# Attention over gathered edges on one core: two of three attention layers reordered into four slots per chunk, with three chunk buffers

### What does this kernel compute?

```
alpha = leaky_relu(a_src[src] + a_dst[dst] (+ a_edge), 0.2)   # (edges, 8)
m     = segment_max(alpha, dst)
ea    = exp(alpha - m[dst])
den   = segment_sum(ea, dst)
out   = segment_sum(xp[src] * (ea / den[dst])[:, :, None], dst)
```

### What was edited?

The chunk buffers (`rows`, `istage`, `places`, `hot`, `lane`, `flag`, `parts`) go from two to three. The body of a chunk becomes four slots of one block. In slot b of chunk c, DVE multiplies block b of chunk c, then adds the sum of block b - 1, and then does one quarter of the chain of chunk c + 1; PE does the matmuls of that quarter, then the sum of block b, then the expansion of block b of chunk c + 2; the score of chunk c + 2 is formed at the end of slot 3. The targets of a chunk are no longer read into one partition and spread by a matmul (`spread`, four in a chunk): the transfer writes them to all 125 partitions, and ACT reads them there. ACT's one-hot matrices are made in place, without the `away` buffers. The factor that rescales `acc` is copied to SBUF (`held`) and applied in slot 0 of the next body. Nothing is changed in layers 0 and 1.

```diff
+    RING = 3
+    LEAD = 2 * B
-        rows = sb("rows", [ROWS, 2, RUN, RW])
-        places = sb("places", [1, 2, RUN, P], BF16)
+        rows = sb("rows", [ROWS, RING, RUN, RW])
+        places = sb("places", [P, RING, RUN * P], BF16)
 ...
             @block.gpsimd
-                        if after(c, 2):
-                            pool_wait(pool, summed, (c - 2) * B + b + 1)
+                        if not known(c, RING):
+                            pool_wait(pool, summed, (c - RING) * B + b + 1)
 ...
             @block.sync
-                    sp.dma_start(places[:, h], places_of[:, bass.ds(c * RUN, RUN), :]).then_inc(loaded[h], 16)
+                    sp.dma_start(places[:, r], targets[:, bass.ds(c * (RUN * P), RUN * P)].to_broadcast([P, RUN * P])).then_inc(loaded[r], 16)
 ...
             @block.tensor
-                def body(c, h):
-                    ...
-                    pe.wait_ge(factored, c + 1)
-                    pe.wait_ge(hotset, c * B + 1)
-                    pe.matmul(factor, hot[0:1, h, 0, :], fade[:, 2], start=True, stop=True).then_inc(spreadf, 1)
-                    for b in range(B):
-                        if not final:
-                            if b < B - 1:
-                                spread(c + 1, 1 - h, b + 1)
-                            expand(c + 1, 1 - h, b, word)
-                        total(c, h, b)
+                def body(c, r, i):
+                    ...
+                    for b in range(B):
+                        if chain and b == 0:
+                            pe.wait_ge(scored, c + 2)
+                            pe.transpose(peak_t, ...).then_inc(turned, 1)
+                        if chain and b == 1:
+                            pe.wait_ge(scanned, c + 2)
+                            pe.transpose(ends_row[:, 0:128], ...)
+                            pe.transpose(ends_row[:, 128:256], ...).then_inc(rowed, 1)
+                        if chain and b == 2:
+                            pe.wait_ge(begun, c + 2)
+                            pe.matmul(starts[:, 0:1], ...)
+                            pe.matmul(starts[:, 1:2], ...).then_inc(colled, 1)
+                        if chain and b == 3:
+                            pe.wait_ge(hotset, (c + 1) * B + 1)
+                            pe.wait_ge(peaked, c + 2)
+                            pe.matmul(factor, hot[0:1, (r + 1) % RING, 0, :], fade[:, 2], start=True, stop=True)
+                            pe.transpose(most_e, most[:], ident[:]).then_inc(returned, 1)
+                        if not known(c, 0):
+                            total(c, r, i, b)
+                        if fresh:
+                            expand(*later(c, r, i, 2), b, word)
 ...
             @block.vector
+                def body(c, r, i):
+                    ...
+                    for b in range(B):
+                        last = block_at(c, r, i, b - 1)
+                        if not known(c, 0):
+                            if b == 0:
+                                dve.wait_ge(weighed, (c + 1) * (2 if own else 1))
+                                ...
+                            message(c, r, i, b)
+                        if chain and b == 3:
+                            dve.wait_ge(returned, e + 1)
+                            ...
+                            dve.tensor_tensor(gap[:, 0], score[:], steps, ALU.subtract).then_inc(gapped, 1)
+                            ...
+                            dve.tensor_copy(held[:], factor).then_inc(holding, 1)
+                        if last:
+                            add(*last, past if b == 0 else now)
+                        if b == 0 and not known(c, 0):
+                            ...
+                            dve.scalar_tensor_tensor(old, held[:]..., 1.0, old, ALU.add, ALU.mult).then_inc(rescaled, 1)
+                        if chain and b == 0:
+                            dve.wait_ge(turned, e + 1)
+                            ...   # scans head and tail
+                        if chain and b == 1:
+                            ...   # wait rowed; lane scans, begins, fade[0]
+                        if chain and b == 2:
+                            ...   # wait colled; scan run; wait faded; fade[2]; scan most
+                    if not ends_at(c, CHUNKS - 2):
+                        assert rate(*later(c, r, i, 2)) == (3 if own else 2)
```

More of the change, by code:

```diff
@@ L1405, in _, with attend_phase @@
                 add(CHUNKS - 1, (CHUNKS - 1) % 2, B - 1, word)
-def attend_phase(nc, con, g, layer, acc, ntab, table, places_of, borders, edge_parts=None):
+def attend_phase(nc, con, g, layer, acc, ntab, table, targets, borders, edge_parts=None):
     own = layer == 2
@@ L1440, in attend_phase @@
         begins = sb("begins", [1, 2, RUN, H])
[L1441 to L1447, removed]
+        lane, flag = sb("lane", [1, RING, 2, H * LANE], BF16), sb("flag", [128, RING, 2, P], BF16)
+        fade, held = sb("fade", [1, 3, H]), sb("held", [P, H])
@@ L1462, in attend_phase @@
[L1462 to L1475, removed]
@@ L1477, in after @@
-        def after(c, n):
-            return not isinstance(c, int) or c >= n
+        starts = ps_t[:, 384:386]
+        factor = ps_t[0:P, 392:392 + H]
+        weight = ps_m[0:P, 0:RUN * H].rearrange("p (s h) -> p s h", h=H)
+        staged, setup, broad, hot_ts, expandset, distant, hotset = (
+            sem(n) for n in ("staged", "setup", "broad", "hot_t", "expanded", "distant", "hot"))
+        scored, turned, scanned, rowed, carried, colled, peaked, returned, fading, faded, factored, gapped, weighed, looped = (
+            sem(n) for n in ("scored", "turned", "scanned", "rowed", "carried", "colled", "peaked", "returned", "fading", "faded",
+                             "factored", "gapped", "weighed", "looped"))
@@ new lines, in attend_phase, with rounds @@
+        mset, summed, added, dv, rescaled, begun, holding = (sem(n) for n in ("mset", "summed", "added", "dve", "rescaled", "begun", "holding"))
+        gathered = [sem(f"gathered{k}") for k in range(RING * B)]
+        loaded, laned, partset = ([sem(f"{n}{k}") for k in range(RING)] for n in ("loaded", "laned", "partset"))
+        def rounds(eng, body):
+            for r in range(RING):
+                body(r, r, 0)
+            with eng.Fori(1, CHUNKS // RING - 1) as i:
+                for r in range(RING):
+                    body(i * RING + r, r, i)
+            for c in range(CHUNKS - RING - 1, CHUNKS):
+                body(c, c % RING, c // RING)
@@ new lines, in spans, with known, ends_at, later @@
+        def spans(eng, body):
+            body(-2, RING - 2, -1)
+            body(-1, RING - 1, -1)
+            rounds(eng, body)
+        def known(c, n):
+            return isinstance(c, int) and c < n
+        def ends_at(c, n):
+            return isinstance(c, int) and c >= n
+        def later(c, r, i, k):
+            return c + k, (r + k) % RING, i + (r + k) // RING
+        def block_at(c, r, i, k):
+            e = later(c, r, i, k // B)
+            return None if known(e[0], 0) or ends_at(e[0], CHUNKS) else (*e, k % B)
@@ L1483, in _, with stage @@
             def _(pool):
-                def stage(c, h):
-                    pool.tensor_copy(istage[:, h], g["srcs"][:, bass.ds(c * RUN, RUN)]).then_inc(staged, 1)
-                def body(c, h):
+                def stage(c, r, i):
+                    if not known(c, RING):
+                        for k in range(B):
+                            pool.wait_ge(gathered[r * B + k], i * (16 * G))
+                        pool.nop(nofuse=True)
+                    pool.tensor_copy(istage[:, r], g["srcs"][:, bass.ds(c * RUN, RUN)]).then_inc(staged, 1)
@@ L1488, in body @@
+                def body(c, r, i):
                     pool_wait(pool, staged, c + 1)
                     for b in range(B):
-                        if after(c, 2):
-                            pool_wait(pool, summed, (c - 2) * B + b + 1)
[L1492 to L1497, removed]
+                        if not known(c, RING):
+                            pool_wait(pool, summed, (c - RING) * B + b + 1)
+                        if b == B - 1 and not ends_at(c, CHUNKS - 1):
+                            stage(*later(c, r, i, 1))
@@ L1498, in body @@
                         for u in range(G):
                             s = b * G + u
[L1500 to L1503, removed]
+                            pool.indirect_dma_start(out=rows[:, r, s, :], out_offset=None, in_=table,
+                                                    in_offset=bass.IndirectOffsetOnAxis(ap=istage[:, r, s:s + 1], axis=0)).then_inc(gathered[r * B + b], 16)
@@ L1521, in turned_hots @@
                     n = c * B + b
-                    k = b % 2
-                    act.wait_ge(spreadset, n + 1)
-                    if b >= 2 or after(c, 1):
+                    if b == 0:
+                        act.wait_ge(loaded[r], i * 16 + 16)
+                    if b >= 2 or not known(c, 1):
```

(121 more changed lines are left out.)

166 lines of the change are left out of this document (75 added, 91 removed).

### What did one profiled run look like?

One profiled execution on the slowest core, in us unless ns is written; L12 is line 12 of the kernel. 1 busy time (PEld: TensorE's weight loads), 2 busy tenths in 40 slices (PEclk: granted clock), 3 DMA queues, 4 the chain that ended last, 5 costly groups with the idle time before them and its releaser, 6 DMA issues. The chain is left out here.

```text
span 4473.2 us, 59364 instructions
## 1 busy us (share of the span) xinstructions
PE 2934.3 (66%) x13774; PEld 2185.9 (49%) x13775; DVE 2317.2 (52%) x5369; ACT 1604.4 (36%) x3613; POOL 1802.5 (40%) x1951
## 2 busy tenths in 40 slices
PE   1322259997276999999993577776771477676771
PEld 0212149996134666666662355554550355554551
DVE  5011026665544777777775245444448344444447
ACT  0000014443013545545551344444441344444441
POOL 5777740000103455445540445544540255555440
PEclk9555579999598999999996666666665666667665
DMA  2000000000224555555540222222221232222220
GB/s 86 1 1 1 1 1 2 2 2 1 64 77 119 160 151 157 155 146 160 154 133 14 81 75 77 77 71 73 74 69 29 74 84 77 77 79 80 74 76 29
DMA packets 205585, 320.51 MB, mean 72 GB/s; under 512 B 101460, under 2 KB 143853, under 8 KB 205262
## 3 DMA queue, kind: packets, MB, share of 16 engines
q0 software_dynamic: 91904, 245.16, 20.0%
q1 hardware_dynamic: 113615, 74.60, 6.3%
HBM read 293.71 MB, written 27.81 MB: 72 GB/s over the span
## 5 line engine op out<-in xcount | busy, mean ns | idle before, releaser
L1500 POOL DMA_INDIRECT t_rows<-table_h,t_istage x896 | 852.3, 951 | 801.2 <-PE t_pso L1597 465.1
L1597 PE MATMUL t_pso<-t_rows,t_hot 125*125 125x272 f32 (+1 forms) x1792 | 665.0, 533 | 15.8 <-DVE t_rows L1711 12.2
L1103 POOL DMA_INDIRECT b_rows<-table_kv,b_istage x448 | 477.6, 1066 | 426.4 <-PE b_pso L1240 303.5
L1597 PEld LDWEIGHTS t_pso<-t_rows,t_hot 125*125 125x125 f32 x1792 | 446.1, 262 | 126.7 <-issue 18.3
L372 POOL DMA_INDIRECT rotation_list<-r_pstage,r_istage x400 | 393.4, 984 | 144.7 <-issue 142.3
L511 ACT COPY r_neu<-r_psn 128x384 f32<-128x384 f32 (+2 forms) x448 | 184.1, 418 | 616.8 <-remote 364.4
L1642 DVE TENSOR_TENSOR acc<-acc,t_pso 125x272 f32 (+1 forms) x448 | 192.9, 431 | 374.1 <-PE t_pso L1597 156.4
L1526 ACT ACTIVATE t_away_t<-t_psb,t_minus 125x500 f32<-125x500 f32 x224 | 151.4, 676 | 638.8 <-PE t_psb L1573 381.8
L534 PE MATMUL r_psn<-r_neu 128*128 128x128 f32 x768 | 164.0, 298 | 310.0 <-issue 170.9
L1583 PEld LDWEIGHTS t_pss<-node_scores,t_hot_t 125*125 125x125 f32 x1792 | 317.7, 265 | 68.3 <-issue 62.7
L1583 PE MATMUL t_pss<-node_scores,t_hot_t 125*125 x1792 | 328.5, 315 | 0.6 <-issue 0.5
(11 more groups left out here) (382 smaller groups left out, 5633.2 us busy)
## 6 DMA issues: line engine op xcount, KB each, us to landing
t_rows<-table_h,t_istage POOLq DMA_INDIRECT x896
b_attr<-in_attr_t SPq DMA_DIRECT2D x224, 62.5 KB
b_places<-targets SPq DMA_DIRECT2D x28, 488.3 KB
b_rows<-table_kv,b_istage POOLq DMA_INDIRECT x448
table_h<-d_stage SPq DMA_DIRECT2D x50, 132.8 KB
rotation_list<-r_pstage,r_istage POOLq DMA_INDIRECT x400
rotation_list<-l_pad SPq DMA_DIRECT2D x1, 4806.0 KB, 14.2
t_flag<-flags SPq DMA_DIRECT2D x56, 62.5 KB
```

The costliest lines, as they stand in the source:

```text
L1103: pool.indirect_dma_start(out=rows[:, h, s, :], out_offset=None, in_=table, in_offset=bass.IndirectOffsetOnAxis(ap=istage[:, h, s:s + 1], ...
L1500: pool.indirect_dma_start(out=rows[:, h, s, :], out_offset=None, in_=table, in_offset=bass.IndirectOffsetOnAxis(ap=istage[:, h, s:s + 1], ...
L1597: mm = pe.matmul(ps_o[b % 2][0:P, at:at + mw], hot[:, h, b * G + u, :], rows[0:P, h, b * G + u, 0:mw], start=u % PAIR == 0, stop=u % PAIR ...
```

### What were the times without the change?

| what | value |
| --- | --- |
| median of 3 runs | 4475.02 us (4474.92 to 4486.66) |
| profiled execution, its own time | 4475.02 us |
| its span in the profile | 4473.2 us |
| PE busy | 2934.3 us, 66% |
| DVE busy | 2317.2 us, 52% |
| POOL busy | 1802.5 us, 40% |
| ACT busy | 1604.4 us, 36% |

### What did the forecast say?

GpSimd was taken as the bound, about 21 us a chunk, plus 1.2 for waits: 22.2, not 30. Over 56 chunks 437 us saved, 30 back for filling: 4475 - 437 + 30 = 4068, rounded to 4080; 4010 to 4210 in 8 of 10 cases.

### What happened to the run time?

The edit saved 3.4% of the run time.

The changed kernel takes 4330.02 us (median of 8 runs, 4316.14 to 4352.27), the kernel before 4486.83 us beside it (8 runs, 4474.92 to 4496.56): a ratio of 0.9657, 95% interval 0.9635 to 0.9679, 157 us less. The profiled execution took 4352.27 us, its span is 4350.5 us. 4080 us were forecast, in a range of 4010 to 4210: the direction was right, the size was not.

The account below looks back on a forecast made before the run.

Parts of the forecast that it names:

- Order, not work, bounded the kernel before: Layers 2 and 3: no engine full, TensorE idles in the maximum's chain between two chunks' sums; some 30 us a chunk.
- GpSimd as the fullest engine: Layers 2 and 3 after the change: GpSimd sets the pace, about 20.8 us a chunk; VectorE about 18, TensorE 14.4.
- 20.0 us for 16 gathers: GpSimd's time in a chunk: 0.95 + 0.30 us for each gather, 20.0 us for 16.
- the copy and its waits: GpSimd's one copy a chunk, with waits: raises the 20.0 us of gathers to about 20.8 us.
- waits that pass between engines: Between engines in a chunk: 1.2 us added to GpSimd's about 21, giving 22.2 us, called an estimate.
- VectorE's wait ahead of the score: VectorE in each chunk: 1 to 2 us waiting for the last expansion, within its total of about 18 us.
- GpSimd's gathers bound it: Layers 2 and 3: GpSimd's own time, mostly 16 gathers at 0.95 + 0.30 us, bounds a chunk at about 21 us.
- The fill: Layers 2 and 3: the pipeline fills a chunk deeper, some 15 us later in each layer, 30 us back.
- Clock: TensorE: 14.4 us a chunk at full clock, which may fall in part of the chunks; left at half, about 4530 us.
- Transfers: Targets written to 125 partitions make transfers grow; no cost added, since layer 1 moved 158 GB/s.

### Why was the prediction right in direction and wrong in size?

**Order, not work, bounded the kernel before: right in the main.** Chunks of 30.1 us became chunks of 26.8 us (in one window of layer 3) with nearly the same work, and 157 us went. Work had a part in it: the change also took four matmuls a chunk out.

**Main cause of the gain.** The chain of the maximum lies under the sums of the chunk before. One part of the 157 us is smaller and separate: with the targets written to 125 partitions alone, and the four spreading matmuls a chunk gone, the old order took 4439.9 us, 49 us less than the 4488.6 beside it. The other 110 us or so, by difference, came from the slots with the third buffer; since rows lay ready long before their score in the kernel before too (16.5 us or more), what the third buffer gave is not rows sooner, but room for the overlap.

**The step that failed.** The forecast took GpSimd as the fullest engine, 20.0 us for 16 gathers, and allowed 0.8 us for the copy and its waits and 1.2 us for waits that pass between engines: 22.2 us a chunk. The chunk took 26.8 us, 27.4 in the middle of both layers. The 20.0 us were right; the terms for waits were mis-sized, 2.0 us where some 7 were paid. Of the 4.6 us a chunk by which 26.8 exceed 22.2, the first of the two causes below made 2.0 and the second 2.6.

**Main cause of the shortfall, first half: TensorE's order in the slot.** The forecast allowed 1 to 2 us a chunk for VectorE's wait ahead of the score and took the rest of VectorE's waits for hidden. TensorE did a block's sum and only then the expansion for a later chunk, so the score waited for both, behind the last multiplied block; VectorE stood 46 us in 15 chunks there, in waits of up to 6.3 us, and 7 us a chunk for TensorE in the largest of its waits. With the two swapped, and nothing else, those 46 us became 8 in 16 chunks, and the kernel took 4224.4 us and not 4330.0: 106 us, 1.9 us a chunk (2.0 by the rows of GpSimd). Fewer answers came late as well, so how the gain divides between the shorter way to the score and that is open. The diff showed the order; the kernel before had the expansion first. The forecast added the engines' busy times and did not walk one slot through both engines.

**Second half: what 16 gathers cost the other engines.** 1.25 us is what a gather takes GpSimd behind another, and that held. With the order mended, GpSimd made 8 gathers in 10 us and then stood still for 2.4 us, so 16 took 24.8 us. It was not short of time: it stood still for TensorE's count of a finished sum, which in 65 of 68 such pauses was due by the records before the gathers stopped, and which came 1.6 to 1.9 us behind the last gather. VectorE's answers from TensorE were late in the same way (41 us in 300), and VectorE's register instructions, late in such a run of gathers, took 0.7 us and not 0.04 to 0.3, 2.3 us a chunk. Half the gathers brought the kernel to 3896.4 us, 17.8 us a chunk, with no late answer to VectorE and no slow register instruction. Three quarters of the expansion left out changed nothing (4224.6 us); a quarter of the bytes in each gather (4218.7 us), or half of the rows (4228.5 us), changed nothing either.

**"GpSimd's gathers bound it": right in the name, by luck in the way.** With the order mended their number, or the unbroken runs in which they come, does set the pace, but not as GpSimd's full time. The last rows of a chunk lay ready 10.7 us or more before VectorE came for them (16.5 or more in the kernel before); what the gathers took was the other engines' time, and no term of the forecast stood for that.

**The fill:** 30 us forecast, some 45 by the traces (176 us by the chunks' pace, 131 from first gather to last addition of both layers): the direction right, the size half as much again.

**Clock:** the forecast expected the full clock in most of the chunks, and 0.67 to 0.70 was granted, as before the change. What that costs was not settled: matmuls put into the gaps brought 0.75 to 0.77, and 4388.3 us.

**Transfers:** no cost, as forecast. With the targets' transfer cut from 488 KB to 4 KB a chunk the changed kernel took 4338.2 us.

**What stays open.** That long unbroken runs of gathers, late answers and slow register instructions go together is shown: half the gathers, in runs of two, and none of either. By what path they hold TensorE's counts up, and whether the same number of gathers in shorter runs would end it, was not tried; that in the kernel with the order mended no register instruction was slow in the first 5.5 us of a run speaks for trying it.

### What carries over to other kernels?

When two engines are interleaved in slots, walk one slot through both and look at which answer the slower side needs first: put the work that others wait for, and that itself waits for nothing, ahead of the work that waits (106 us here, by swapping two calls). Price an indirect gather by how many instructions there are, since a row count or byte count says nothing about it here; and do not stop at the time that it takes its own engine (1.25 us), but look at what the others lose while gathers run without a pause (8 of them cost 12.4 us here, not 10). And where a wait outlasts its producer's record by microseconds, look at what a third engine issues in that time before blaming the two that are named.

### What did the runs show of the hardware?

While GpSimd issues gathers back to back, TensorE's semaphore counts can come microseconds after the matmul's end in the records (6.4 and 6.0 us in the two cases read above), several at once (four within 0.22 us); most came 1.6 to 2.4 us after GpSimd stopped, some singly while it ran. The Trainium skill, "TensorE: Matmul & The Clock Gate", section "The cost: per-tile semaphore tail", gives a tail of some 25 ns, with 4.7 ns for each tile and 26.3 ns for each increment, where matmuls on tiles of the array each raise a semaphore. The counts in the bursts here are 0.04 to 0.10 us apart, more than that, and a delay of microseconds ahead of them is not in it; the measurement decides.

VectorE's register instructions slow down in the same stretches: 53 took over 0.5 us in 400 us of the kernel with the order mended, none with half of its gathers.

A gather of 64 rows of 1088 bytes, and one of 128 rows of 272 bytes, left the kernel at the time of one with 128 rows of 1088 bytes (4228.5, 4218.7 and 4224.4 us; ratios to the kernel before of 0.9390, 0.9367 and 0.9405, whose intervals overlap). The Trainium skill, "DMA: Bandwidth & Descriptors", section "Anatomy of one DMA — SWDGE (gpsimd) path", says that many descriptors can be emitted before their incremental cost shows; the run with half of the rows agrees (a gather took GpSimd 911 ns there and 955 with all rows, means over 400 us of layer 3).
